# Six fields of block 0 looked up by ones-and-zeros matrix products, and tile 1's squares made from its base

## The edit

Six fields of block 0 (0, 2, 3, 28, 29, 30) are no longer gathered. SyncE loads their ids (128 for each field), repeated over 125 partitions, and their six whole tables, 8 rows to a partition, ahead of all weights. ScalarE copies the ids into PSUM; VectorE compares them with the row numbers, one operation of 125 x 1024 for each field, before it sums and splits the weights; TensorE multiplies the eight 125 x 128 matrices of ones and zeros of a field with its table; ScalarE copies the products to where the gathers land. Up to the first transposes there are 19 gathers instead of 22, and for the whole of block 0 there are 26 instead of 32. The weights are split through four PSUM banks instead of eight. 10 warm-up matmuls instead of 13 start once tile 0's early copies are done, not those of both tiles. Tile 1's squares are made from its base, on chip, at step 3 of tile 0, and the four tiles' squares are made at step 9. Two splits of tower weights move to other steps near the end.

```diff
-SQUARES_TILE, SQUARES_AT, FIRST_SQUARES_AT = FOUR - 2, 7, 3
+SQUARES_TILE, SQUARES_AT, SECOND_SQUARE_AT = FOUR - 2, (7, 9), 3
 FOLD_AT, FOLD2_TILE, FOLD1_TILE = (7, 9), 1, 3
 TURN_TILE, TURN_AT, TURN_OUT_AT = TPB - 3, (8, 11), (10, 12)
 KEEP_AT = (1, 4, 9, 10)
 GATHERED_FIRST = 46
 EARLY = 22
-WARM_MATMULS = 13
+WARM_MATMULS = 10
+HOT = (0, 2, 3, 28, 29, 30)
+HOT_HALF = len(HOT) // 2
+HOT_ROWS, HOT_PARTS, HOT_BUFFERS = 1000, 125, 4
+HOT_CHUNKS = HOT_ROWS // HOT_PARTS
+STAGE_BANKS = 4
-SPLIT_HIGH_AT = {(T - 6, 14): (0,), (T - 5, 14): (1,), (T - 4, 14): (2,), (T - 3, 14): (3,), (T - 2, 14): (4, 5),
-                 (T - 2, 15): (6,), (T - 1, 0): (7,), (T - 1, 2): (8,), (T - 1, 3): (9,), (T - 1, 5): (10,),
-                 (T - 1, 7): (11,)}
-SPLIT_LOW_AT = {(T - 5, 4): (0,), (T - 4, 4): (1,), (T - 3, 4): (2,), (T - 2, 4): (3,), (T - 1, 1): (4,),
+SPLIT_HIGH_AT = {(T - 6, 14): (0,), (T - 5, 14): (1,), (T - 4, 14): (2,), (T - 3, 14): (3,), (T - 3, 15): (4,),
+                 (T - 2, 14): (5,), (T - 2, 15): (6,), (T - 1, 0): (7,), (T - 1, 2): (8,), (T - 1, 3): (9,),
+                 (T - 1, 5): (10,), (T - 1, 7): (11,)}
+SPLIT_LOW_AT = {(T - 5, 4): (0,), (T - 4, 4): (1,), (T - 3, 4): (2,), (T - 2, 4): (3,), (T - 1, 3): (4,),
...
-        whole_banks = [*(bank_[:, :, :].rearrange(flat) for bank_ in (*d_bank, *a_bank)),
-                       l1_bank[:, :], x_bank[:, :], z_bank[:, :]]
+        stage_bank = [bank_[:, :, :].rearrange(flat) for bank_ in (*d_bank, a_bank[0])]
+        hot_ids_bank = (x_bank, z_bank)
+        hot_bank = (a_bank[1][:, :, :].rearrange(flat), l1_bank[:, :])
...
-            return 16 * (F * (b // 2 + 1) - (0 if b % 2 else EARLY))
+            return 16 * (F * (b // 2 + 1) - (0 if b % 2 else EARLY + HOT_HALF))
...
+            sp.dma_start(hot_ids, bass.AP(ids_hot.tensor, ids_hot.offset, [[0, HOT_PARTS], [1, len(HOT) * P]])).then_inc(
+                hot_ids_in, 16)
+            for i, f in enumerate(HOT):
+                sp.dma_start(hot_tables[:, i, :, :], tables[f].rearrange("(p c) d -> p c d", c=HOT_CHUNKS)).then_inc(
+                    hot_tables_in, 16)
...
-                if t == 2:
-                    sp.wait_ge(squared, 2)
+                if t < 4:
+                    sp.wait_ge(squared, 2 * (t - 1))
...
-            stack(1)
...
+            act.wait_ge(hot_ids_in, 16)
+            for half in range(2):
+                nc.scalar.activation(hot_ids_bank[half][0:HOT_PARTS, 0:HOT_HALF * P],
+                                     hot_ids[:, half * HOT_HALF * P:(half + 1) * HOT_HALF * P],
+                                     ACT.Copy).then_inc(hot_ids_ready, 1)
             act.wait_ge(w0_summed, 1)
             nc.scalar.activation(w0h[:, :, :].rearrange(flat), w0_whole, ACT.Copy)
             for q in range(2):
                 last = nc.scalar.activation(w0_stack[F * q:F * (q + 1), :], w0c, ACT.Copy)
             last.then_inc(w0_hi_ready, 1)
             act.wait_ge(w1_in, 16)
-            for k, bank_ in enumerate(whole_banks):
-                fields = slice(HG * k, HG * (k + 1))
+            for k in range(GROUPS):
+                fields, bank_ = slice(HG * k, HG * (k + 1)), stage_bank[k % STAGE_BANKS]
+                wait(act, w1_ready, k + 1 - STAGE_BANKS)
...
-            def square_first(step):
+            def square_one(t, step):
 
                 if step == 0:
-                    act.wait_ge(base_in_sbuf, 1)
-                    nc.scalar.activation(x_bank[F:2 * F, :], xb[F:2 * F, 0, 0, :], ACT.Square).then_inc(squared, 1)
+                    act.wait_ge(base_in_sbuf, t + 1)
+                    if t == 1:
+                        act.wait_ge(z_ready, 2 * CHUNKS)
+                    nc.scalar.activation(x_bank[F:2 * F, :], xb[F:2 * F, t, 0, :], ACT.Square).then_inc(squared, 1)
                 else:
-                    nc.scalar.activation(z_stack[:, 0, :], xb[0:3 * F, 0, 0, :], ACT.Square).then_inc(squared, 1)
+                    nc.scalar.activation(z_stack[:, t, :], xb[0:3 * F, t, 0, :], ACT.Square).then_inc(squared, 1)
...
+                    if t == 0 and at == SECOND_SQUARE_AT:
+                        square_one(1, 0)
+                        square_one(1, 1)
...
-                    if squares_in(t) is not None and at == (FIRST_SQUARES_AT if t == 0 else SQUARES_AT):
+                    if squares_in(t) is not None and at == SQUARES_AT[t == 0]:
...
-            act.wait_ge(gathered_early, 16 * EARLY)
+            def hot_out(half):
+
+                act.wait_ge(hot_looked_up, HOT_HALF * (half + 1))
+                at = 0
+                for fields in ((slice(0, 1), slice(2, 4)), (slice(28, 31),))[half]:
+                    cols = (fields.stop - fields.start) * D
+                    last = nc.scalar.activation(landing[0][:, fields, :].rearrange(flat),
+                                                hot_bank[half][:, at:at + cols], ACT.Copy)
+                    at += cols
+                last.then_inc(hot_landed, 1)
+
+            hot_out(0)
+            act.wait_ge(hot_landed, 1)
+            act.wait_ge(gathered_early, 16 * (EARLY - HOT_HALF))
...
+            hot_out(1)
+            act.wait_ge(hot_landed, 2)
             act.wait_ge(gathered[0], all_gathered(0))
             for t, c in ROLLED_BY_ACT:
                 roll(t, c)
             base_out(0, x_bank[:, :])
             high_part(0, 0)
             high_part(0, 1)
-            square_first(0)
+            square_one(0, 0)
             high_part(0, 2)
             high_part(0, 3)
-            square_first(1)
+            square_one(0, 1)
...
+            dve.wait_ge(hot_rows_made, 1)
+            for i in range(len(HOT)):
+                dve.wait_ge(hot_ids_ready, i // HOT_HALF + 1)
+                wait(dve, hot_looked_up, i + 1 - HOT_BUFFERS)
+                of = hot_ids_bank[i // HOT_HALF][0:HOT_PARTS, i % HOT_HALF * P:(i % HOT_HALF + 1) * P]
+                part, col = (list(step) for step in of.ap)
+                row_part, row = (list(step) for step in hot_rows.ap)
+                nc.vector.tensor_tensor(one_hot[i % HOT_BUFFERS],
+                                        bass.AP(of.tensor, of.offset, [part, [0, HOT_CHUNKS], col]),
+                                        bass.AP(hot_rows.tensor, hot_rows.offset, [row_part, row, [0, P]]),
+                                        ALU.is_equal).then_inc(hot_ready, 1)
+
...
-            for k, bank_ in enumerate(whole_banks):
-                fields = slice(HG * k, HG * (k + 1))
+            for k in range(GROUPS):
+                fields, bank_ = slice(HG * k, HG * (k + 1)), stage_bank[k % STAGE_BANKS]
...
+            dve.wait_ge(hot_landed, 2)
...
-                    nc.tensor.matmul(l1_bank[:, :], w1h[:, 0, :], w1h[:, 0:HG, :].rearrange(flat), start=True, stop=True)
+                    nc.tensor.matmul(x_bank[:, :], w1h[:, 0, :], w1h[:, 0:HG, :].rearrange(flat), start=True, stop=True)
...
-                    pe.wait_ge(stacked[t % 2], 48 * ((t + 1) // 2))
+                    if t == 1:
+                        pe.wait_ge(stack_ready, 2)
+                    else:
+                        pe.wait_ge(stacked[t % 2], 48 * (t // 2))
...
+            pe.wait_ge(hot_tables_in, 16 * len(HOT))
+            for i in range(len(HOT)):
+                pe.wait_ge(hot_ready, i + 1)
+                cols = slice(i % HOT_HALF * D, (i % HOT_HALF + 1) * D)
+                for c in range(HOT_CHUNKS):
+                    last = nc.tensor.matmul(hot_bank[i // HOT_HALF][:, cols], one_hot[i % HOT_BUFFERS][:, c, :],
+                                            hot_tables[:, i, c, :], start=c == 0, stop=c == HOT_CHUNKS - 1)
+                last.then_inc(hot_looked_up, 1)
             pe.wait_ge(ident_made, 2)
-            pe.wait_ge(w1_ready, len(whole_banks))
-            pe.wait_ge(gathered_early, 16 * EARLY)
+            pe.wait_ge(w1_ready, GROUPS)
+            pe.wait_ge(hot_landed, 1)
+            pe.wait_ge(gathered_early, 16 * (EARLY - HOT_HALF))
             transposes(0, 0, first_turn[0])
-            pe.wait_ge(rolled_early, 2 * sum(len(early_fields(c)) for c in range(CHUNKS + 1)))
+            early_of_tile = sum(len(early_fields(c)) for c in range(CHUNKS + 1))
+            pe.wait_ge(rolled_early, early_of_tile)
             warm(WARM_MATMULS)
+            pe.wait_ge(rolled_early, 2 * early_of_tile)
             spread_fields(0, 0, x_bank[:, :])
             for k in range(CHUNKS):
                 spread_fields(0, k + 1, spread_bank[0][k])
+            pe.wait_ge(hot_landed, 2)
```

More of the change, by code:

```diff
@@ L71, with build_cin_tower @@
 HALF_B = 512
-def build_cin_tower(nc, dense_t, ids, tables, w0_pairs, w0_swapped, w0_last, w1, wt1, bt1, wt2, bt2, wt3, out):
+def build_cin_tower(nc, dense_t, ids, ids_hot, tables, w0_pairs, w0_swapped, w0_last, w1, wt1, bt1, wt2, bt2, wt3, out):
     ctx = ExitStack()
@@ L125, in build_cin_tower @@
         flat = "p a b -> p (a b)"
```

(33 more changed lines are left out.)

## The computation

```python
e = jnp.stack([tbl_0[ids[:, 0]], ..., tbl_31[ids[:, 31]]], axis=1)   # 1024 x 32 x 32
prev = x0 = e
for W in (filter_0, filter_1):                     # 32*32 -> 128, 32*128 -> 128
    z = jnp.einsum('bhd,bmd->bhmd', x0, prev).reshape(b, h * m, d)
    prev = jax.nn.relu(jnp.einsum('bpd,pn->bnd', z, W[0]))
    outs.append(prev)
z = jnp.sum(jnp.concatenate(outs, axis=1), axis=-1)
h = jnp.concatenate([z, dense_ctx], axis=1)
h = jnp.maximum(h @ W_top1 + b_top1, 0.0)
h = jnp.maximum(h @ W_top2 + b_top2, 0.0)
y = h @ W_top3
```

## Where the time went without the edit

| what | before |
|---|---|
| timed, median of 3 | 1687.47 us |
| profiled execution, its own time | 1683.34 us |
| profiled execution, span | 1681.5 us |
| TensorE matmul busy | 1636.0 us (97%) |
| VectorE busy | 1540.7 us (92%) |
| ScalarE busy | 1428.0 us (85%) |
| GpSimd busy | 1475.9 us (88%) |
| TensorE busy in 0 to 20, 20 to 40, 40 to 60, 60 to 80 us | 0.00, 1.41, 19.14, 17.23 us |
| TensorE busy in 80 to 110 us | 30.00 us |
| DMA rate in 0 to 20, 20 to 40 us | 149, 13 GB/s |

### One profiled run, no edit

One profiled execution on the slowest core, in us unless ns is written; L12 is line 12 of the kernel. 1 busy time (PEld: TensorE's weight loads), 2 busy tenths in 40 slices (PEclk: granted clock), 3 DMA queues, 4 the chain that ended last, 5 costly groups with the idle time before them and its releaser, 6 DMA issues.

```text
span 1681.5 us, 29351 instructions
## 1 busy us (share of the span) xinstructions
PE 1636.0 (97%) x7213; PEld 1342.6 (80%) x7213; DVE 1540.7 (92%) x4890; ACT 1428.0 (85%) x4731; POOL 1475.9 (88%) x1158
## 2 busy tenths in 40 slices
PE   0999999999999999999999999999999999999999
PEld 0788888888888888888888888888888888888876
DVE  1799999999999999999999999999999999999995
ACT  4788888888988898888988888888888889889896
POOL 7799899998999999999899989999899997877873
PEclk9999999999999999999999999999999999999999
DMA  3222222212322222221322222221222222122100
GB/s 78 74 83 75 59 84 79 67 58 66 97 61 64 76 68 72 77 67 53 100 67 59 72 60 89 74 72 57 70 92 62 60 75 75 62 98 67 48 2 1
DMA packets 78136, 114.19 MB, mean 68 GB/s; under 512 B 11689, under 2 KB 28617, under 8 KB 77962
## 3 DMA queue, kind: packets, MB, share of 16 engines
q1 hardware_dynamic: 69770, 108.08, 19.4%
q0 software_dynamic: 8192, 4.21, 2.9%
HBM read 93.57 MB, written 6.30 MB: 59 GB/s over the span
## 4 chain that ended last, share of the span: by engine, by line
PE 95%; POOL 2%; DMA 1%; issue 1%; ACT 1%; DVE 0%; SPq 0%; ACTq 0%; DVEq 0%
PE a_bank L963 14%; PE d_bank L963 14%; PE a_bank L965 14%; PE a_bank L964 14%; PE d_bank L965 14%; PE d_bank L964 14%; PE l_bank L949 3%; PE l_bank L951 3%; PE l_bank L950 3%; POOL landing L401 2%; PE l_bank L954 1%; DMA x_four<-x_rows 0%; PE z_bank L1063 0%; ACT scaled L538 0%; SPq L315 0%
## 5 line engine op out<-in xcount | busy, mean ns | idle before, releaser
L538 ACT ACTIVATE scaled<-a_bank,e_ring 128x128 f32<-128x128 f32 x4096 | 1182.0, 396 | 203.7 <-PE a_bank L965 199.1
L814 DVE SCALAR_TENSOR_TENSOR mixed<-d_bank,e_ring,scaled 128x128 f32<-128x128 f32 x4096 | 1130.0, 340 | 80.2 <-ACT scaled L538 67.5
L405 POOL TENSOR_TENSOR pair<-mixed 128x512 f32<-128x512 f32 x512 | 660.2, 1305 | 108.7 <-DVE mixed L814 94.1
L963 PE MATMUL a_bank<-w1h,p_hi 128*128 128x512 f32 x1024 | 402.6, 393 | 3.2 <-ACT scaled L538 2.9
L963 PE MATMUL d_bank<-w1h,p_hi 128*128 128x512 f32 x1024 | 398.7, 389 | 0.6 <-DVE mixed L814 0.6
L965 PE MATMUL a_bank<-w1h,p_lo 128*128 128x512 f32 x1024 | 398.8, 389 | 0.0
L964 PE MATMUL a_bank<-w1l,p_hi 128*128 128x512 f32 x1024 | 398.8, 389 | 0.0
L965 PE MATMUL d_bank<-w1h,p_lo 128*128 128x512 f32 x1024 | 398.5, 389 | 0.0
L964 PE MATMUL d_bank<-w1l,p_hi 128*128 128x512 f32 x1024 | 398.3, 389 | 0.0
L405 POOL TENSOR_TENSOR a_sum<-pair 128x512 f32<-128x512 f32 x256 | 332.1, 1297 | 20.1
L401 POOL DMA_INDIRECT landing<-in_tbl,ids_all x256 | 245.6, 959 | 46.9 <-issue 15.1
(11 more groups left out here) (195 smaller groups left out, 1122.7 us busy)
## 6 DMA issues: line engine op xcount, KB each, us to landing
xb<-x_rows SPq DMA_DIRECT2D x310, 256.0 KB
z_stack<-sq_hi SPq DMA_DIRECT2D x126, 64.0 KB
landing<-in_tbl,ids_all POOLq DMA_INDIRECT x256, 5.0
x_rows<-x_t SPq DMA_DIRECT2D x32, 128.0 KB
x_four<-x_rows SPq DMA_DIRECT2D x16, 256.0 KB
z_stack<-sq_lo SPq DMA_DIRECT2D x63, 64.0 KB
x_rows<-x_t SPq DMA_DIRECT2D x32, 64.0 KB
landing<-in_wt SPq DMA_DIRECT2D x1, 512.0 KB, 6.3
```

The costliest lines, as they stand in the source:

```text
L405: nc.gpsimd.tensor_tensor(out_, in0, in1, ALU.add).then_inc(pool_summed, 1)
L538: last = nc.scalar.activation(scaled[:, at % (2 * HALF), h * N:(h + 1) * N], a_bank[a_no(t, at)][:, h, :], ACT.Copy, scale=e_ring[:, t % ( ...
L814: last = nc.vector.scalar_tensor_tensor(out=mixed[:, slot, cols], in0=d_bank[d_no(t, at)][:, h, :], scalar=e_ring[:, t % (2 * TPB), field: ...
L963: nc.tensor.matmul(o, p_hi[:, par, cols], hi, start=True, stop=False)
```

## Expected

It took the start as bound by GpSimd's gather issues and the 32nd's landing. Gathers 7.4 us plus squares 2.5 made 9.9; less 1.5 for preparation, 8.4, rounded to 8: 1679.5 us, range 1675.5 to 1683.5.

## Measured

Run time stayed within half a per cent, down by 0.28%.

| | before | after |
|---|---|---|
| timed, median | 1686.32 us of 8 runs (1684.69 to 1687.51) | 1681.84 us of 8 runs (1680.02 to 1682.46) |
| ratio, with its 95% interval | | 0.9972 (0.9961 to 0.9982) |
| profiled execution, its own time | 1683.34 us | 1682.46 us |
| profiled execution, span | 1681.5 us | 1680.6 us |
| mean granted clock of TensorE, run by run | 1.000 in 4 of 26, 0.998 or 0.999 in 22 | 1.000 in 8 of 8 |

The kernel is 4.5 us faster, 0.28%, with an interval of 0.18 to 0.39%. The two profiled executions differ by 0.9 us only; where the other 3.6 us are is the first question. (The clocks of before are those of the 26 runs that were timed beside the experiments, the profiled one among them. The 8 runs in the row of the medians are others, and their clocks are not on record.)

What follows compares the result with a forecast made beforehand.

Steps and rivals of the forecast that it cites:

- the start: Before tile 0: bound by GpSimd's gather issues and the 32nd's landing; six fewer give 7.4 us, less 1.5 us for preparation.
- the squares: Tile 1's squares: ScalarE's 3.24 us and TensorE's 2.77 us wait for the four-tile load goes, counted as 2.5 us.
- six fewer gathers: Start of the kernel: the last gather's landing moves from 44.8 to about 37.3 us, and tile 0 with it, 7.4 us.
- the preparation: Before tile 0: later weights, compares and row copies end up to 1.5 us past the last gather; 1.5 us taken off.
- The compares: VectorE, ahead of the weights: six operations of 1024 columns, an estimated 8 us, to about 15 us.
- The layer 2 weights: Loads at the start: with 1.15 MB of ids and tables ahead, the weights land near 20 us instead of 14.3.
- the split: Weights' split before the early copies: ends near 29 to 30 us, just after the 19 early gathers at 28.5 us.
- the warm-up: TensorE before tile 0: through at 37.5 to 39 us, up to 1.5 us past the last gather.
- The two small moves at the end: End of the kernel: named as one place where the change acts, with no size given.
- no gap on TensorE from 80 us on: From 80 us on: TensorE has no gap, so the change acts only earlier and in two small moves.

## Afterwards

### Why the prediction was right, and for the wrong reason

The forecast was 1679.5 us (1675.5 to 1683.5), 8 us faster; the kernel took 1681.84 us, 4.5 us faster. The time is in the range by luck: two terms missed in opposite directions, the start bringing nothing of its 5.9 us (7.4 less 1.5) and the squares more than twice their 2.5. Besides, the forecast counted from a median of three runs, 1687.47 us, where that of eight is 1686.32.

**The main cause of the measured gain is the removed wait for the squares' load in tile 0**, where ScalarE, and TensorE behind it, stood until the four tiles' rows (`x_four`) had come from DRAM. With the squares' part of the change alone (tile 1's squares made from its base, on chip) the kernel took 1680.41 us, 5.9 us below before; the look-ups and the moves near the end on top of it cost 1.4 us by the medians, though the two intervals overlap. The forecast counted 2.5 us for it, from a trace in which TensorE waits 2.77 us. The mechanism was right and the size was off by more than half. A second trace of the kernel before shows why: in it the wait was 3.80 us, and TensorE's granted clock fell to 0.50 within it and stayed there to about 72.3 us, which made twelve matmuls take 5.2 us instead of 2.7. Wait and clock together cost 6.3 us there. 22 of 26 runs of the kernel before had a mean clock of 0.998 or 0.999 and took 1684.2 to 1687.9 us; the four with 1.000, the one whose trace the forecast read among them, took 1682.5 to 1683.6 us. The changed kernel had 1.000 in all its runs. The trace that was read was not a typical one, and this stood in the data: its own time, 1683.34 us, was 2.8 us below the lowest of the three timed runs, 1686.11.

**The step that failed is the first: that six fewer gathers move tile 0 by 7.4 us, less 1.5 us for the preparation.** Tile 0's first matmul stood at 54.27 us before and at 54.85 us after. Over three traces with the look-ups (and the loads in the same order) it lay between 53.78 and 54.85 us and over three without them between 54.27 and 54.34, so it did not move. The gathers were indeed in about 6 us before they were asked for, but the look-ups' own path took as long as the six gathers had.
- The look-ups' time on TensorE was put at nothing in the sum, without a reason. They take 3.4 us a field, 20.7 us for six (15.74 to 36.43 us), in TensorE's order ahead of the first transposes. With one of eight products for each field, tile 0 began 3.8 us earlier and the time was 1677.49 us.
- The compares were sized well, 1.2 us each, but not their waits: with four buffers for six fields the last two waited 6.8 and 2.2 us for TensorE, and VectorE came to the weights at 24.0 us, not at 15. The split of the layer 2 weights started behind that, at 26.6 us.
- The layer 2 weights were expected to land near 20 us. They were issued 7 us later (9.92 instead of 2.97 us) and landed at about 24 us. The bytes were counted, not the queue's time to issue six loads, 5.9 us; in the first 10 us the core's DMA moved 98 GB/s, where before it moved 210. In the changed kernel this landing stood hidden behind the compares. With the look-ups cut to an eighth it was the bound: the split started at 24.3 us and TensorE waited for its end to 33.6 us.
- So the split ended at 35.7 us, not at 29 to 30, and the warm-up at 45.5 us, not at 37.5 to 39.

**The two small moves at the end, of splits of tower weights, were named and given no price.** What they cost is not shown. The timed ratios with and without them are both 0.9972. From layer 1's last product for tile 60 to the output the trace of the changed kernel without them took 135.1 us; of four kernels with them two took 136.1 and 136.2 us, and two 134.9 and 135.0. The forecast also had no gap on TensorE from 80 us on; the trace before has two in the last tiles, 0.6 and 0.2 us, too small to matter.

The look-ups with the tail's moves but without the squares' part took 1682.69 us, 3.6 us below before, though tile 0 began 0.3 us later. Its wait for the squares' load was 1.7 us, and 4 of its 10 runs had a clock below 1.000. So the look-ups alone seem to win by the same wait, a little shortened and less often followed by a low clock, and they bring nothing more once the squares' part has removed it. In that trace the load took 5.4 us from its issue instead of 6.5; why was not isolated.

### What to carry to other kernels

Price a wait on TensorE by many runs, not by one trace. Where the timed runs lie above the profiled one and their mean granted clock is below 1.000, look for a stretch at half clock behind the wait: here it added 2.5 us to one of 3.8, and the wait was the first thing to remove.

When a gather is replaced by arithmetic, draw the new path from its first load to its last copy, with buffers, queue issues and the engine's order. What it pushes back (here weights and their split) counts as well as what it does itself, and a gain behind a path that is no shorter is zero. And take the start from more than one trace: here the same start spread over 1.1 us.

### What the runs showed of the hardware

- In one run of the kernel before, TensorE's granted clock fell from 1.00 to 0.50 (the 1.2 GHz level) within a wait of 3.80 us; in another run of the same program it stayed at 1.00 through a wait of 2.77 us. With the clock at 0.50, matmuls of 512 columns stood 0.427 us apart, and 0.227 us at 1.00; it rose behind some 5 us of gapless matmuls.
- A float32 product of a 125x128 ones-and-zeros matrix with 32 columns of a table shows as two weight loads and two matmuls, at 0.21 us a pair (3.4 us for 16 pairs). That is the pace of four weight loads of 128x128 right behind them in the same trace (0.90 us), while four at 53.6 us took 0.47. So the look-ups seem to have run at the slower of the two paces, though the granted clock of the profile reads 1.00 there; what they take at the faster one no run shows. The Trainium skill (TensorE: Matmul & The Clock Gate, LDWEIGHTS (loading the stationary operand)) says that a load's time goes by its columns and not by its rows. The trace agrees as far as it goes: loads of 96x128 and of 128x128 both took 188 ns (medians). Their columns were 128 throughout.
- Six loads of 125 KB in 1 KB pieces kept SyncE's queue issuing for 5.9 us (5.5 to 5.7 us in four other traces), where before the layer 2 weights were issued at 2.97 us.
- The Trainium skill (DMA: Bandwidth & Descriptors, Issuing engines are not separate DMA queues) says that all DMAs share the same 16 engines and interleave, whichever engine started them. The tables' landing, at 13.8 us with the weights held back and at 15.7 us beside them, agrees.
